# Overflow tiles of a mixture-of-experts stage moved behind the output store, with one-hot bias products, a turned tile laid from the back, and one loop for seven experts

## The edit

- The overflow tiles run only after the normal output has been stored, and only if there are any; they then gather again and add to the output. The tile of expert 7 follows that of expert 6 directly, in the same loop.
- The second bias is no longer gathered for every token behind the first tile. Its eight rows are loaded once, split, and multiplied by a transposed one-hot choice (`oh8T`) into the banks in which expert 7's rows are spread. Transposing the one-hot marks moves from the last tile into the first.
- The turned hidden tile is laid out from the back of its region, so that its first chunks no longer overlap the normalised tokens that the scatter reads; the wait for the scatter moves from chunk 0 of the first tile to chunk 5.
- The gather of finished rows starts when 10 of the last tile's 16 chunks are used.
- In attention, the division by the row sum of the two shortest of every five steps passes from VectorE to ScalarE.

```diff
@@ -45,6 +45,8 @@
 SCH = 2 * FCH
 AHEAD = 3
 LAST_BANK = (0, 2, 6, 4, 0)
+Y_BACK_AT = 10
+OVER_N2 = 5
...
@@ -65,6 +67,7 @@
 FILL_BUSY = 8
 STEPS = PAIRS * C
 PRS = 5
+SHORT = 2
...
@@ -184,8 +188,9 @@
                      ("b1r", [96, 2, 128], F32)],
                     [("vh", [P, C, D], F32R), ("vl", [P, C, D], F32R)],
                     [("n2", [P, C, D], F32), ("h2T", [128, DC, NP], F32)],
-                    [("hTTh", [128, DF // 128, CAP], F32R), ("hTTl", [128, DF // 128, CAP], F32R),
-                     ("ohl", [128, C, P], F32R)])
+                    [("oh7T", [128, C, P], F32R), ("oh8T", [128, C, P], F32R),
+                     ("r3pad", [128, RB - 2 * C * P - 2 * DF // 128 * CAP], F32),
+                     ("hTT", [128, FCH, 2, JW, CAP], F32R)])
         raw += [R1["raw2"], R1["raw3"]]
         front_w = [(whi[i], wlo[i]) for i in range(F_SLOTS)] + [(R2["whif"], R2["wlof"])]
         whi += [R0["whi3"]]
@@ -213,8 +218,13 @@
         v = (R3["vh"], R3["vl"])
         n2, h2T = R3["n2"], R3["h2T"]
         rt, tp, iotac, oh0 = R1["rt"], R1["tp"], R1["iotac"], R1["oh0"]
-        ohl = R3["ohl"]
-        hTT = (R3["hTTh"], R3["hTTl"])
+        oh7T, oh8T, hTT = R3["oh7T"], R3["oh8T"], R3["hTT"]
+        def hTT_part(i, n):
+            return hTT[:, FCH - 1 - n, i, :, :]
+        b2h, b2l = whi[1][0:E, 0:D], wlo[1][0:E, 0:D]
...
+        def normed_of(u):
+            t, r = divmod(u, 2)
+            m, c = divmod(t, C)
+            short = c < SHORT
+            return s_nm[short], 2 * (m * SHORT + c if short else m * (C - SHORT) + c - SHORT) + r + 1
...
@@ -428,19 +446,24 @@
                                      ).then_inc(s_raw[n % RAWS], 16)
             weights(0, 0)
-            with sp.Fori(1, E - 1) as t:
+            with sp.Fori(1, E) as t:
                 weights(t, t)
             sp.wait_ge(s_route, 1)
             n_over = sp.value_load(over[0:1, 0:1], min_val=0, max_val=K_OVER)
-            with sp.Fori(0, K_OVER) as s:
-                e = sp.value_load(over[0:1, bass.ds(s + 1, 1)], min_val=0, max_val=E - 1)
-                with sp.If(s < n_over):
-                    weights(e, s + E - 1)
-            weights(E - 1, n_over + E - 1)
             for c in range(C):
                 sp.wait_ge(s_fin, c + 1)
                 for r0, r1 in PARTS:
                     sp.dma_start(tok(out)[r0:r1, c, :], base[r0:r1, c, :]).then_inc(s_out, 16)
+            with sp.If(n_over > 0):
+                with sp.Fori(0, K_OVER) as s:
+                    e = sp.value_load(over[0:1, bass.ds(s + 1, 1)], min_val=0, max_val=E - 1)
+                    weights(e, s + E)
+                sp.wait_ge(s_out, 32 * C)
+                for c in range(C):
+                    sp.wait_ge(s_fin2, c + 1)
+                    for r0, r1 in PARTS:
+                        sp.dma_start(tok(out)[r0:r1, c, :], base[r0:r1, c, :]).then_inc(s_out2, 16)
+                sp.wait_ge(s_out2, 32 * C)
             sp.wait_ge(s_out, 32 * C)
...
+            g.dma_start(bc[1][0:E, :], b2[:, :]).then_inc(s_b2in, 16)
...
+            g.dma_start(ys_d[0:CAP, :], bc[0][0:CAP, :]).then_inc(s_yst, 16)
...
-            g.wait_ge(s_base, C)
-            for c in range(C):
-                g.indirect_dma_start(out=x2[:, c, :], out_offset=None, in_=b2[:, :],
-                                     in_offset=bass.IndirectOffsetOnAxis(ap=eidx[:, c:c + 1], axis=0)
-                                     ).then_inc(s_b2g[c], 16)
-            def tile(t):
+            def next_in(t):
                 g.wait_ge(s_hgT, t + 1)
                 g.dma_start(hs[0:CAP, :], hs_d[bass.ds((t + 1) * CAP, CAP), :]).then_inc(s_hs, 16)
-                g.wait_ge(s_yev, 2 * t + 2)
+            def y_out(t):
+                g.wait_ge(s_yev, 2 * t)
                 g.dma_start(ys_d[bass.ds(t * CAP, CAP), :], ysb[0:CAP, :]).then_inc(s_yst, 16)
+            def y_back(c, at):
+                g.indirect_dma_start(out=x2[:, c, :], out_offset=None, in_=ys_d[:, :],
+                                     in_offset=bass.IndirectOffsetOnAxis(ap=at[:, c:c + 1], axis=0)
+                                     ).then_inc(s_yg[c], 16)
+            g.wait_ge(s_scat, 16 * C)
+            next_in(0)
+            with g.Fori(1, E) as t:
+                next_in(t)
+                y_out(t)
+            g.wait_ge(s_base, C)
             g.wait_ge(s_route, 1)
+            g.wait_ge(s_yst, 16 * E)
+            g.wait_ge(s_used, SCH * (E - 1) + Y_BACK_AT)
+            for c in range(C):
+                y_back(c, slot1)
+            for c in range(C):
+                g.wait_ge(s_yg[c], 16)
             n_over = g.value_load(over[0:1, 0:1], min_val=0, max_val=K_OVER)
-            g.wait_ge(s_scat, 16 * C)
-            with g.Fori(0, E - 1) as t:
-                tile(t)
-            with g.Fori(0, K_OVER) as s:
-                with g.If(s < n_over):
-                    tile(s + E - 1)
-            g.wait_ge(s_yev, 2 * (n_over + E - 1) + 2)
-            g.dma_start(ys_d[bass.ds((n_over + E - 1) * CAP, CAP), :], ysb[0:CAP, :]).then_inc(s_ylast, 16)
-            g.wait_ge(s_ylast, 16)
-            g.wait_ge(s_base2, C)
-            for c in range(C):
-                g.indirect_dma_start(out=x2[:, c, :], out_offset=None, in_=ys_d[:, :],
-                                     in_offset=bass.IndirectOffsetOnAxis(ap=slot1[:, c:c + 1], axis=0)
-                                     ).then_inc(s_yg[c], 16)
-            for c in range(C):
-                g.wait_ge(s_yg[c], 16)
+            with g.If(n_over > 0):
+                with g.Fori(0, K_OVER) as s:
+                    next_in(s + E)
+                    y_out(s + E)
+                y_out(TILES)
+                g.wait_ge(s_yst, 16 * (TILES + 1))
+                g.wait_ge(s_yin, C)
+                for c in range(C):
+                    y_back(c, slot2)
+                for c in range(C):
+                    g.wait_ge(s_yg[c], 32)
...
+            def normed(u):
+                n = (u // 2 % C + 1) * P
+                a.wait_ge(s_rs, u // 2 + 1)
+                act.activation(pr[:, u % PRS, 0:n], pr[:, u % PRS, 0:n], ACT.Copy,
+                               scale=rsum[:, u // 2 % 2, u % 2:u % 2 + 1]).then_inc(s_nm[1], 1)
...
                         hi(pT_last(pT[0], i // C - 1), last_turned(), s_trh5)
+                if i < STEPS and i % C < SHORT:
+                    normed(2 * i)
+                    normed(2 * i + 1)
...
@@ -784,16 +828,19 @@
             tile_hi(DC)
             split_hi(3, 0)
-            def tile(t, first=False, last=False):
+            def y_read(t):
+                a.wait_ge(s_used, SCH * t)
+                a.wait_ge(s_yst, 16 * t)
+                act.activation(ysb[0:CAP, 0:HB], ps[0:CAP, 4, 0:HB], ACT.Copy).then_inc(s_yev, 1)
+            def tile(t, first=False):
                 for k in range(SCH):
-                    if k == 0:
-                        for n in range(AHEAD if first else 0, AHEAD):
+                    if k == 0 and not first:
+                        for n in range(AHEAD):
                             split_hi(n, t)
-                        if not first:
-                            a.wait_ge(s_used, SCH * t)
-                            a.wait_ge(s_yst, 16 * t)
-                        act.activation(ysb[0:CAP, 0:HB], ps[0:CAP, 4, 0:HB], ACT.Copy).then_inc(s_yev, 1)
+                        y_read(t)
                     if k + AHEAD < SCH and not (first and k == 0):
                         split_hi(k + AHEAD, t)
                     if 1 <= k <= FCH:
@@ -804,31 +851,34 @@
                                        ).then_inc(s_hidev, 1)
                     if 2 <= k <= FCH + 1:
                         a.wait_ge(s_bia, FCH * t + k - 1)
-                        if first and k == 2:
+                        if first and k - 2 == OVER_N2:
                             a.wait_ge(s_scat, 16 * C)
-                        hi(hTT[0][:, JW * (k - 2):JW * (k - 1), :], bia[:, k % 2, :, :], s_hTh2, ACT.Relu)
-                    if last:
-                        if k == FCH + 2:
-                            a.wait_ge(s_ohT, 1)
-                            hi(ohl[:, :, :], blocks(6, 128, C, P), s_ohl)
-                        continue
+                        hi(hTT_part(0, k - 2), bia[:, k % 2, :, :], s_hTh2, ACT.Relu)
+                    if first and k - 2 == OVER_N2:
+                        a.wait_ge(s_ohT, 1)
+                        hi(oh8T[0:E, :, :], blocks(4, E, C, P), s_ohl)
+                        hi(oh7T[:, :, :], blocks(6, 128, C, P), s_ohl)
                     if k in TILE_STEPS:
                         tile_part(t + 2, TILE_STEPS[k])
                     if k == max(TILE_STEPS):
                         tile_hi(DC * t + 2 * DC)
             tile(0, first=True)
-            with a.Fori(1, E - 1) as t:
+            with a.Fori(1, E) as t:
                 tile(t)
+            a.wait_ge(s_b2in, 16)
+            a.wait_ge(s_used, SCH * (E - 1) + FCH + 6)
```

(197 more changed lines are left out.)

6 lines of the change are left out of this document (removed).

## The computation

```python
h2 = _ln(x, ln2_g, ln2_b).reshape(-1, d)
gate_logits = h2 @ Wg
w, sel = jax.lax.top_k(gate_logits, K)          # K = 1
w = jax.nn.softmax(w.astype(jnp.float32), axis=-1).astype(x.dtype)
combine = jnp.zeros((n, Wg.shape[1]), x.dtype).at[jnp.arange(n)[:, None], sel].add(w)
hid = jax.nn.relu(jnp.einsum('nd,edf->enf', h2, W1) + b1[:, None, :])   # W1: 8 x 768 x 3072
y = jnp.einsum('enf,efd->end', hid, W2) + b2[:, None, :]                # W2: 8 x 3072 x 768
moe = jnp.einsum('ne,end->nd', combine, y)
return x + moe.reshape(b, t, d)
```

## The kernel as it stood

| what | value |
|---|---|
| median of 3 runs | 958.65 us (956.98 to 960.81) |
| the profiled execution's own time | 956.24 us |
| its span, mean granted TensorE clock | 954.7 us, 0.967 |
| TensorE / VectorE / ScalarE busy | 874.0 (92%) / 714.1 (75%) / 544.7 us (57%) |
| first product of the last tile; end of its last product | 878.10 us; 942.91 us |
| TensorE idle in the first tile, ahead of 492.26 us | 5.22 us |
| TensorE idle behind 870 us, in one piece | 7.0 us |
| gather of finished rows, from issue to landing (median of 5) | 10.8 us |

### Profiler output for the unedited kernel

One profiled execution on the slowest core, in us unless ns is written; L12 is line 12 of the kernel. 1 busy time (PEld: TensorE's weight loads), 2 busy tenths in 40 slices (PEclk: granted clock), 3 DMA queues, 4 the chain that ended last, 5 costly groups with the idle time before them and its releaser, 6 DMA issues.

```text
span 954.7 us, 14785 instructions
## 1 busy us (share of the span) xinstructions
PE 874.0 (92%) x5429; PEld 843.1 (88%) x5429; DVE 714.1 (75%) x1089; ACT 544.7 (57%) x748; POOL 95.1 (10%) x91
## 2 busy tenths in 40 slices
PE   7999898989997888898877989999999999997886
PEld 7999898989996666798877989999999999996886
DVE  7996266773326999843756989898989899896775
ACT  4503232262326777624455778787878788784561
POOL 2000014230003100021540000000000000000400
PEclk9999799999999999899888999999999999998989
DMA  7020007356217500330598999999999999999972
GB/s 222 9 92 1 2 1 141 74 159 103 100 51 207 222 1 1 82 100 1 191 260 288 316 364 356 369 347 376 352 377 358 367 376 356 381 304 353 282 255 81
DMA packets 117020, 197.56 MB, mean 207 GB/s; under 512 B 34583, under 2 KB 83951, under 8 KB 116966
## 3 DMA queue, kind: packets, MB, share of 16 engines
q1 hardware_dynamic: 107796, 169.08, 53.9%
q0 software_dynamic: 7344, 25.70, 8.5%
q10 hardware_dynamic: 1826, 2.06, 0.8%
HBM read 178.90 MB, written 17.90 MB: 206 GB/s over the span
## 4 chain that ended last, share of the span: by engine, by line
PE 63%; DVE 18%; DMA 7%; issue 5%; ACT 4%; POOL 1%; DVEq 1%; SPq 0%; ACTq 0%; POOLq 0%
PE ps L1630 16%; PE ps L1616 14%; PE ps L1273 12%; PE ps L1449 7%; DMA raw<-in_L_ffn_W 5%; DVE wlo L844 5%; PE ps L1302 4%; DVE pTl L844 2%; PE ps L1509 2%; PE ps L1603 2%; DVE pr L1044 2%; DMA hs_d<-n,slot 2%; DVE pr L1051 1%; ACT whi L565 1%; POOL hs_d L523 1%
## 5 line engine op out<-in xcount | busy, mean ns | idle before, releaser
L844 DVE TENSOR_TENSOR wlo<-raw,whi 128x2304 fp32r<-128x2304 f32 x137 | 350.5, 2569 | 24.3 <-ACT whi L565 20.1
L565 ACT ACTIVATE whi<-raw 128x2304 fp32r<-128x2304 f32 x139 | 296.0, 2132 | 108.5 <-DMA raw<-in_L_ffn_W 38.5
L1616 PE MATMUL ps<-whi,hgh 128*128 128x384 f32 x384 | 136.8, 356 | 10.0 <-issue 7.0
L1616 PE MATMUL ps<-whi,hgl 128*128 128x384 f32 x384 | 132.1, 344 | 0.0
L1630 PE MATMUL ps<-whi,hTTh 128*128 128x384 f32 x384 | 131.6, 343 | 0.0
L1616 PE MATMUL ps<-wlo,hgh 128*128 128x384 f32 x384 | 131.5, 342 | 0.0
L1630 PE MATMUL ps<-wlo,hTTh 128*128 128x384 f32 x384 | 129.8, 338 | 0.0
L1630 PE MATMUL ps<-whi,hTTl 128*128 128x384 f32 x384 | 129.7, 338 | 0.0
L1616 PEld LDWEIGHTS ps<-whi,hgh 128*128 128x128 f32 x384 | 75.0, 195 | 10.8 <-issue 7.9
L1616 PEld LDWEIGHTS ps<-wlo,hgh 128*128 128x128 f32 x384 | 74.9, 195 | 0.0
L1616 PEld LDWEIGHTS ps<-whi,hgl 128*128 128x128 f32 x384 | 74.4, 194 | 0.0
(11 more groups left out here) (276 smaller groups left out, 1761.9 us busy)
## 6 DMA issues: line engine op xcount, KB each, us to landing
raw<-in_L_ffn_W SPq DMA_DIRECT2D x128, 1152.0 KB, 6.8
hs_d<-bc POOLq DMA_DIRECT2D x13, 384.0 KB, 6.3
raw<-in_L_gnn_W SPq DMA_DIRECT2D x4, 1152.0 KB, 5.5
ys_d<-ysb POOLq DMA_DIRECT2D x8, 384.0 KB, 5.9
hs<-hs_d POOLq DMA_DIRECT2D x7, 384.0 KB, 5.5
raw<-in_L_ffn_Wv SPq DMA_DIRECT2D x6, 384.0 KB, 5.8
raw<-in_L_ffn_Wq SPq DMA_DIRECT2D x6, 384.0 KB, 5.4
raw<-in_L_ffn_Wk SPq DMA_DIRECT2D x6, 384.0 KB, 6.0
```

The source lines that it names most:

```text
L565: act.activation(out_, in_, func).then_inc(s, 1)
L844: dve.tensor_tensor(out_, in_, hi_, ALU.subtract).then_inc(s, 1)
L1616: ins = mm(ps[0:CAP, k % 2, 0:FW], l, rr, start=m == 0 and j == 0, stop=m == DC - 1 and j == 2)
```

## Timing with the edit

Faster: a run takes 3.4% less time than it did.

The kernel after takes 925.19 us (median of 4 runs, 922.63 to 930.92), the kernel before 959.14 us (956.98 to 960.81): a ratio of 0.9656, 95% interval 0.9605 to 0.9706. That is 34 us less, where 22 were forecast.

The account below looks back on a forecast made before the run. From 500 us expert tiles set the end, with TensorE and DMA (361 GB/s, share 1.02) nearly matched, so only TensorE's gaps can be won. Sum: 958.65 - 17 - 6 - 2 + 3 + 1 = 937.7, say 937 us, between 929 and 948.

Parts of the forecast that it names:

- The front: First tile's scatter wait and the stop at 550 to 560 us: 6 us of 8 taken as gain, the DMA being saturated.
- the wait for the scatter: First tile no longer waits for the scatter: 14.33 us on the chain, of which TensorE felt 5.2 us.
- The stop at 550 to 560 us: Where the bias gather and its five additions stand; claimed to lose 3 us, counted as removed.
- The discount: At the front, only 6 of 8 us were taken as gain because the DMA is saturated there.
- The end: Seventh tile's end through last tile: 17 us gone, counting the 7 us gap and the 64.8 us last tile.
- the gap at the skipped overflow slots: Between seventh and last tile all engines walk skipped slots, TensorE busy 3.02 of 10 us; 7 us gap removed.
- the crowding of the last tile by the row gather: Finished-row gather crowds last tile's weights: chain waits 14.39 us on one load, TensorE loses 5.3 us more, clock 0.71.
- Attention: In attention 24 of VectorE's 60 scalings (424 ns on average) pass to ScalarE, nearly as busy: 2 us gained.
- What the change adds: First-tile transposes and copies, last-tile preparation of an unused tile, bias products, leaving the loop into closing code: 3 us added.
- The late gather: Gather of finished rows, started six chunks before the end, may land just too late: 1 us added.

## Review

### Why the kernel became faster, and where the prediction missed

**The main cause.** The kernel before ran two indirect gathers, each of 625 rows of 3 KB (one for the second bias, one for the finished rows), while it was fetching weights with DMA engines that had nothing to spare, once in the first and once in the last of eight expert tiles. The change removes the first (eight bias rows are loaded instead and multiplied by one-hot marks) and moves the second behind the last weight load. Each was tried by itself. With only the bias gather and its additions taken out of the kernel before, it took 944.85 us instead of 958.72. With only the row gather moved back to the start of the last tile, the kernel after took 938.70 us instead of 925.19. The first is 13.9 us. The second, 13.5 us, is what the gather costs when it stands beside the weight loads. Together they are most of the 34 us.

**How a gather costs 13 us.** While it is in flight the DMA engines stay busy (a share of 1.02 to 1.03), but in the 10 us stretches most filled by it they move 238 to 278 GB/s, where a steady tile has 361. Weight loads whose median from issue to landing is 5.5 to 7.7 us take 13.7 and 13.8 us beside a gather, and one on the chain 18.79 us. TensorE runs out of weights and stops for 3 to 6 us at a time. In the kernel before, the 10 us behind such stops show a granted clock of 0.68 to 0.71, a mean between its levels of 2.4 GHz (1.00) and 1.2 GHz (0.50). The Trainium skill, "DMA: Bandwidth & Descriptors", section "Queues, rings and completion order", says that each DMA engine takes turns, packet by packet, between the queues that have work for it. By that rule a gather from GpSimd's queue takes turns from SyncE's weight loads while both are in flight. The traces agree: on the chain of the first tile a load took 14.88 us before and 7.68 after. Sharing alone would leave the total rate as it is, and here the total fell; why it falls at a full share is not shown.

**The front, forecast at 6 us: the step that failed.** The prediction counted one stop of TensorE at the wait for the scatter (5.2 us), put the cost of the bias gather at 3 us where its additions stand (550 to 560 us), and took off 2 us because the DMA was saturated. The gather, however, is issued at 478 to 488 us and lands 16.1 us later, in the first tile. The second stop there, 5.57 us ahead of 510.88 us, is its work and was in no term of the sum. So is a part of the first stop (5.22 us with the gather, 3.08 without). With the bias gather and its additions alone taken out, the first tile went from 70.4 to 59.7 us and the second from 57.2 to 55.0. With the whole change, the first two tiles together went from 127.6 us to 114.4 in the profiled executions, and to 109.9 and 110.9 in two other kernels with the same front: 13 to 18 us where 6 were forecast. The stop at 550 to 560 us, which the prediction did count, is not clearly won: in the profiled execution of after a stop of 1.88 us stands at 541 us, and the second tile is as long as before (57.0 us). The discount was wrong in kind: it took the full DMA as a limit that would stay, but a part of that load was the gather itself. With it gone, the weight loads landed in 5.9 us by the median instead of 13.7.

**The wait for the scatter** got too much weight. With the turned tile laid from the back and nothing else changed, the kernel took 957.75 us, not told apart from 958.72, and its first tile lost 2.5 us. The stop only moved to the next limit. With the bias gather gone as well, the first tile lost another 4 us in the trace and the kernel took 939.19 us.

**The end, forecast at 17 us** for the gap at the skipped overflow slots and the crowding of the last tile by the row gather, was right in its causes and in size: the seventh tile with its gap lost 7.0 us and the last tile 10.8. The walk over the empty overflow slots is the smaller part. With the slots taken out alone, the gap went, the last tile stayed at 65.7 us, and the kernel gained 4.9 us (2.8 to 7.0). The rest belongs to the place of the row gather: with it back at the start of the last tile, that tile took 67.0 us instead of 54.0.

**Attention, forecast at 2 us**, is not shown. The stretch from its start to the first tile took 180.9 to 183.1 us in five kernels with all scalings on VectorE and 180.4 to 182.1 us in three with 24 of them on ScalarE. Between 230 and 400 us VectorE's busy time for them fell by 7.6 us (22.9 to 15.3), but the stage hardly did. The means, 181.9 and 181.2, differ by less than each group spreads.

**What the change adds, forecast at 3 us, with 1 us more for a late gather**: 3.7 us, nearly all behind the last product (15.5 us instead of 11.8). The late gather, for which the 1 us stood, is not on the chain; the one-hot bias products are, as the chain of the kernel after shows:

```profile
913.95 2.30 PE ps L1710 x12
916.25 3.45 PE ps L1715 x12
919.70 0.89 PE ps L1710 x2
920.59 0.55 PE ps L1715 x2
```

L1710 are the bias products and L1715 the spreading of the last expert's rows. Before, ten spreading products on the chain took 1.81 us. In the first tile the transposed marks add one wait of 0.99 us and about 1 us of transposes.

**The sum.** Timed by medians, the bias gather taken out and the turned tile laid from the back, together on the kernel before, gave 18.9 us (958.07 to 939.19), taking out the overflow slots 4.3 and moving the row gather 13.5. Less the 3.7 us added, these make 33.0 of the 34 us. The traced stages give 27 to 32 us: 13 to 18 at the front and 17.8 at the end, less 3.7. The two profiled executions themselves lie only 25.3 us apart. That of after is the slowest of its four, 5.7 us above the median, and came late into attention by 3.6 us; that of before is 2.9 us below its median.

### What to carry to other kernels

Ask of every transfer when it is in flight, by its issue time and its time to landing, and not where its data are used. In a stage whose loads set the pace, an indirect gather can cost more than its bytes (13 us here for 1.9 MB, which at 361 GB/s are 5.3 us), and so can plain copies (7.7 us). Move it behind the last load, or replace it by a few rows and a one-hot product. A stop that two causes share is won in full only when both are gone: read the rate beside the share, and check which cause comes next before a gain is counted.

### What was not expected of the hardware

- A DMA share of 1.03 went with anything from 238 GB/s (the row gather at the start of the last tile, 870 to 880 us) to 364 GB/s (the kernel after, 870 to 880 us). The share alone does not tell that the weights flow at their rate.
- At the start of the last tile, five indirect gathers of 375 KB each lengthened it by 13.0 us, and five plain copies of the same size, on the same queue and at the same point, by 7.7 us, in one trace of each. Plain copies landed in a median of 10.5 us, the gathers in 15.7 us, and gathers issued behind the last weight loads in 7.9 us.
- The granted clock fell to its lower level (0.50, 1.2 GHz) in the closing products of the kernel after, although TensorE had worked without a stop until then. Eight of them, from 917.0 to 919.4 us, came 0.32 us apart. Two more kernels have the bias products, those that fetch the finished rows at the start of the last tile, by gather or by plain copies, and their traces show the same drop behind these products. In the traces of the five kernels without them the clock stays at 0.99 to 1.00 up to TensorE's last product. What lowered the clock was not tried.

```profile
917.00:919.40 2.40, 2.40 (x9) 2.19 (x7) 0.88 (x1) 0.00 (x0) 0.00 (x0) 0.50 0.00 0
920.50:923.70 3.20, 3.20 (x13) 1.75 (x12) 1.91 (x2) 0.00 (x0) 0.00 (x0) 1.00 0.90 276
```

- From 920.5 to 923.7 us the clock is full again. There bias and spreading products follow each other in pairs and take 0.27 us each, where ten spreading products of before took 0.18 us each (1.81 us), and the twelve bias products ahead of them in after 0.19 us each (2.30 us). So the closing products cost more than their number says; why they are slower in turn was not tried.
